# One-hots of a graph network's gather passes: eight 128-column comparisons with a scalar key in place of one of 1024 columns

**Profiler page.** How to read it: one execution, slowest core, us unless ns; L and a number is a source line. 1 busy time by engine, 2 the same in 40 slices (tenths; PEclk the granted TensorE clock), 3 DMA queues, 4 the chain that set the end, 5 groups by cost and what they waited for, 6 DMA issues and landing times. The chain is left out here.

```text
span 9572.4 us, 119109 instructions
## 1 busy us (share of the span) xinstructions
PE 5128.4 (54%) x24437; PEld 4185.3 (44%) x24438; DVE 3889.6 (41%) x7087; ACT 1887.6 (20%) x4458; POOL 5335.7 (56%) x5002
## 2 busy tenths in 40 slices
PE   6544444445554655557333335964585554657562
PEld 1211111445554655544222224954574553656552
DVE  9877776211212221236454545361231245223124
ACT  6400000000000100014333333150131123102010
POOL 5466665677764777745555553017726642771762
PEclk8766666555555555568666666575575567558555
DMA  0011111111112111113111111131141123111113
GB/s 17 7 34 33 36 36 37 21 22 21 22 21 69 21 22 22 21 54 124 27 27 28 28 27 36 38 113 22 21 152 37 20 71 115 21 20 59 22 20 117
DMA packets 339749, 397.28 MB, mean 42 GB/s; under 512 B 159072, under 2 KB 167008, under 8 KB 339360
## 3 DMA queue, kind: packets, MB, share of 16 engines
q1 hardware_dynamic: 189088, 264.64, 8.3%
q0 software_dynamic: 150528, 131.36, 7.5%
HBM read 211.57 MB, written 182.44 MB: 41 GB/s over the span
## 5 line engine op out<-in xcount | busy, mean ns | idle before, releaser
L749 PE MATMUL PS<-work 128*128 x14112 | 3058.8, 422 | 2292.7 <-DVEq L733 936.7
L749 PEld LDWEIGHTS PS<-work 128*128 128x128 f32 x14112 | 3024.6, 332 | 2330.3 <-issue 2330.0
L707 POOL DMA_INDIRECT work<-t_g,work x1568 | 1735.4, 1107 | 818.6 <-issue 468.7
L724 DVE TENSOR_TENSOR work<-iota,key_s 128x1024 f32<-128x1024 f16 x490 | 600.5, 1226 | 2280.8 <-remote 975.4
L707 POOL DMA_INDIRECT work<-t_y,work x784 | 879.9, 1122 | 1044.5 <-DMA work<-idx_d 808.3
L724 DVE TENSOR_TENSOR work<-iota,key_d 128x1024 f32<-128x1024 f16 x392 | 480.6, 1226 | 1978.5 <-remote 1010.9
L707 POOL DMA_INDIRECT work<-t_s,work x784 | 861.0, 1098 | 756.3 <-DMA work<-idx_s 521.1
L766 ACT COPY acc<-PS 128x512 f32 x441 | 258.1, 585 | 4784.0 <-remote 2371.5
L881 PE MATMUL PS<-vmix,work 128*128 128x192 bf16 (+1 forms) x2352 | 491.7, 370 | 707.0 <-issue 451.6
L546 PE MATMUL PS<-work,upper 128*128 128x392 f16 x782 | 367.0, 469 | 641.3 <-DVE work L411 349.6
L853 POOL DMA_INDIRECT work<-t_a,work x392 | 374.1, 954 | 529.4 <-issue 305.2
(11 more groups left out here) (186 smaller groups left out, 5276.4 us busy)
## 6 DMA issues: line engine op xcount, KB each, us to landing
r<-work SPq DMA_DIRECT2D x147, 256.0 KB, 2.3
work<-r SPq DMA_DIRECT2D x147, 256.0 KB, 2.7
work<-t_g,work POOLq DMA_INDIRECT x1568
t_y<-work SPq DMA_DIRECT2D x98, 256.0 KB, 2.0
t_s<-work SPq DMA_DIRECT2D x98, 256.0 KB, 2.0
work<-in_x SPq DMA_DIRECT2D x49, 256.0 KB
t_g<-work SPq DMA_DIRECT2D x49, 256.0 KB
t_g<-work SPq DMA_DIRECT2D x14, 896.0 KB, 5.4
```

The source lines that it names most:

```text
L707: e.indirect_dma_start(out=rows[:, (k * BT + u) * D:(k * BT + u + 1) * D], out_offset=None, in_=q.table, in_offset=bass.IndirectOffsetOnAx ...
L724: nc.vector.tensor_tensor(onehot[w].rearrange("p (u k) -> p u k", u=GS), iota16[:, 0:P].unsqueeze(1).to_broadcast([P, GS, P]), q.key[:, ds ...
L749: ins = nc.tensor.matmul(PS[:, ds(at[GS + u], D)], onehot[w][:, u * P:(u + 1) * P], rows[:, ds(at[u], D)], start=False, stop=True, skip_gr ...
```

**Timings so far.**

| | us |
|---|---|
| measured time, median of 3 | 9563.26 |
| profiled execution, its own time | 9574.41 |
| its span | 9572.4 |
| PE busy | 5128.4 (54%) |
| GpSimd (POOL) busy | 5335.7 (56%) |
| VectorE (DVE) busy | 3889.6 (41%) |
| ScalarE (ACT) busy | 1887.6 (20%) |
| L749, the steps' matmuls, 14112 records | 3058.8 |
| L707, the gathers, 3136 in three groups | 1735.4 + 879.9 + 861.0 |
| L724, the one-hots, 882 in two groups | 600.5 + 480.6 |

**Computes.**

```python
for _ in range(num_layers):              # layer 0; ei holds the edges in both directions
    out_ls.append(cur)
    msg = w[:, None] * cur[row]
    cur = jax.ops.segment_sum(msg, col, num_segments=n)
...
return p.at[idx_i].add(i2)               # layer 1, i2 is a message per edge
...
agg = jax.ops.segment_sum(h[src], dst, num_segments=n)             # layer 2, twice
...
neighbor_sum = jax.ops.segment_sum(x[col], row, num_segments=n)    # layer 3, twice
```

**Patch.** The comparison of a group's 1024 columns with eight keys, each broadcast over 128 columns (a tensor_tensor with two inputs in on-chip memory), becomes eight comparisons of 128 columns, each a tensor_scalar whose scalar is the key of the partition. The last of the eight signals. Inputs stay f16 (the counting row) and f32 (the keys), the output stays f32.

```diff
             def step(g, w):
                 if not (isinstance(g, int) and g < 2 and q.k == 0):
                     e.wait_ge(group_done, q.g0 + g - 1)
-                nc.vector.tensor_tensor(onehot[w].rearrange("p (u k) -> p u k", u=GS),
-                                        iota16[:, 0:P].unsqueeze(1).to_broadcast([P, GS, P]),
-                                        q.key[:, ds(g * GS, GS)].unsqueeze(2).to_broadcast([P, GS, P]),
-                                        ALU.is_equal).then_inc(group_onehots, 1)
+                for u in range(GS):
+                    ins = nc.vector.tensor_scalar(onehot[w][:, u * P:(u + 1) * P], iota16[:, 0:P],
+                                                  q.key[:, ds(g * GS + u, 1)], None, ALU.is_equal)
+                ins.then_inc(group_onehots, 1)
                 batch = e.value_load(step_needs[q.part, ds(g * 2, 1)], min_val=1, max_val=BATCHES)
                 e.wait_ge(landed, batch + q.b0)
```

**Forecast.** GpSimd's gathers were taken to set the pace of the eight gather passes. Of 524 us of hold-up, 75 per cent (390 us) less some 35 us for VectorE gave 355 us saved: 9,210 us, range 9,070 to 9,430.

**Effect.** Change in run time: +4.3%.

The kernel became slower: 9992.27 us (median of 9 runs, 9986.39 to 9999.79) against 9584.68 us (10 runs) on the same chips, a ratio of 1.0432 with a 95% interval of 1.0414 to 1.0450. The forecast was 9,210 us. The granted TensorE clock was 0.50 of full speed in the passes before and after, so the clock has no part in it.

What follows compares the result with a forecast made beforehand.

Steps and rivals of the forecast that it cites:

- one 1024-column comparison makes a gather last 1.88 us in place of 0.94: In the gather passes: VectorE's tensor_tensor of 1.22 us holds GpSimd's gathers up, 524 us over all 3136 gathers.
- the eight small ones would not: In the gather passes: eight tensor_scalar of 128 columns leave GpSimd unhindered, with gathers near 0.95 us throughout.
- VectorE had room for the comparisons themselves: On VectorE, per group: eight comparisons take 2.4 us against 1.22, barely fitting 2.17 us idle; some 35 us lost in all.
- 75 per cent of the 524 us of hold-up would come back: In the eight gather passes: about 390 us return; the rest does not, as GpSimd waits for row buffers where TensorE lags.
- GpSimd sets the pace of the eight gather passes: In the eight gather passes: indirect gathers follow each other 0.30 us apart, and TensorE catches up behind them.
- the small comparisons hold gathers up as well: Rival, gather passes: scalar comparisons into f32 raise the 524 us hold-up to about 900, time about 9,900 us; slower: chance 0.15.

**Why the prediction was wrong.**

**The main cause of the measured outcome.** The comparison of 1024 columns held up about one gather in five, and that was of use. Without it gathers run 1.25 us apart in longer unbroken stretches, and beside them two things go slowly: TensorE's report of a finished group comes up to tens of microseconds late, and VectorE gets through its own short instructions slowly. The run that shows it is the kernel after the change with nothing but a GpSimd instruction of 0.225 us behind each gather, so that gathers start 1.38 us apart: it took 9331.67 us, where the same kernel with an instruction too short to alter the gathers' rate took 9954.57 us and the kernel before 9586.32 us on the same chip. The opposite edit agrees: with the single comparison kept, and only its counting row moved to PSUM so that it no longer holds gathers up (946 ns each in place of 1107), the kernel took 1.024 times the time of before.

**What the prediction had right.** It read that one 1024-column comparison makes a gather last 1.88 us in place of 0.94, and that the eight small ones would not: the mean gather fell from 1107 to 952 ns. It read that VectorE had room for the comparisons themselves: eight of 128 columns took 1.7 us (2.4 were allowed) where 2.17 us were idle beside 1.22 of work, and the pass that has no gathers went from 331 to 333 us. The Trainium skill, "SBUF — State Buffer", section "Who interferes with whom", says that a VectorE instruction with two inputs in SBUF, the on-chip memory, contends with a GpSimd instruction that reads from it, and of such contention that whoever comes first has the shared ports for its whole instruction while the other is blocked. The trace agrees: a gather that started 0.2 us into the comparison, which then had 1.02 us to run, took 1.86 us in place of 0.94, one that started 0.5 us into it 1.54 us, and a gather that was under way when the comparison started took 0.94 us. So does the run with one input in PSUM, with 946 ns. The same section infers that a tensor_tensor doesn't stall GpSimd's making of DMA descriptors; here a tensor_tensor did hold indirect gathers up, and the measurement decides. Eight tensor_tensor of 128 columns, also with two such inputs, left gathers at 955 ns: a hold-up that lasts only as long as a short instruction costs next to nothing.

**The step that failed.** It said that 75 per cent of the 524 us of hold-up would come back, because GpSimd sets the pace of the eight gather passes. That took each engine's time per piece of work as fixed and asked only who is busiest. GpSimd did save 485 us, and the passes went from 603 us on average to 664. GpSimd didn't set the pace even before: 392 gathers at 1107 ns and 0.30 us between them are 552 us, and VectorE waited for rows only 34 us a pass, 29 more than in the pass without gathers. That is some 230 us over the eight passes, about the most that quicker rows alone could give back. The saved time became waiting for room: stops for the indices of the next batch went from 63 to 225.

**Where a pass's time went.** VectorE's records tell for what it waited. The table has us per gather pass, the mean of eight, and in brackets the pass without gathers; the time of a pass runs from its first to its last finished group.

| | before | after | one comparison, row in PSUM | eight, gathers 1.38 us apart |
|---|---|---|---|---|
| pass | 603 (331) | 664 (333) | 650 (331) | 577 (333) |
| VectorE waits for TensorE's report | 354 (126) | 202 (30) | 433 (126) | 152 (30) |
| VectorE waits for rows | 34 (5) | 12 (5) | 7 (5) | 93 (5) |
| VectorE's own instructions and the rest | 213 (199) | 449 (297) | 209 (199) | 330 (297) |

With the single comparison and free gathers, what grew is the wait for TensorE's report. With eight comparisons it did not grow: what grew is the time that VectorE spends on its own instructions, by 236 us a pass where the pass without gathers has 98 us more. The two can't be priced apart from these sums, since a late report isn't seen as a wait while VectorE is still busy. Both shrink when gathers start 1.38 us apart. SyncE reports a batch as landed only after it has sent the indices for the batch four further on, and for that it waits for TensorE's report too. From the landing of a batch's last row to SyncE's report it took 16.0 us on average before the change, 35.1 us after it, and 0.2 us with the pause. That is no cause of the slower kernel, since VectorE waited less for rows after the change than before: it shows how far the quicker gathers had run ahead of where they were needed.

**The kernel before has late reports too.** It has two kinds of stretches. In one, VectorE's comparison came every 3.4 us and held every second gather up, two gathers took 3.4 us, and reports were on time. In the other, VectorE was waiting, nothing held the gathers, they ran 1.25 us apart, and the wait lasted: one-hots started 36 us after the group that they waited for had ended. The prediction took its rows from a stretch of the first kind and read the hold-up as a cost. Late reports are as many before as after (about 80 over 10 us among those on record in either), so the change did not bring them in.

**The rival, the longer sequence of VectorE.** It is real, and by the runs it weighs about as much as the free gathers. The change nearly doubles VectorE's records per group (15.6 to 29.5), and instructions of its sequencer that show about 0.7 us went from 66 to 1038 in the eight gather passes, with none in the pass without gathers. With the single comparison kept and the gathers free there were 28 of them and the kernel was 2.4 per cent slower (1.8 to 3.0). With the single comparison kept and seven one-column comparisons added ahead of it there were 715, and the kernel was 2.0 per cent slower (1.4 to 2.7), though a third of the hold-up was gone there too (1053 ns a gather). With both, as after the change, it was 4.3 per cent slower. The shares aren't isolated more closely than that. Both depend on the rate of the gathers: at 1.38 us eight comparisons took 9331.67 us and the single one 9362.90 us.

**What stays open.** The runs show that beside unbroken gathers TensorE's reports come late and the sequencers of VectorE and SyncE are slow. Which part of the chip they share there was not tried, nor whether a late report means a report held back or a last matmul that ended later than its record says. That it is the rate, and not another property of the longer pause (it reads and writes on-chip memory, where the short one only writes), rests on these two instructions alone. Nor was it tried where between 1.25 and 1.38 us the delay sets in, or whether the pause would help the kernel before.

**The other side, as it was named.** The strongest way to a slower kernel was put as "the small comparisons hold gathers up as well", at 9,900 us. The time came near that by luck, and for the opposite reason.

**What to carry to other kernels.**

When an engine off to the side is held up, ask what it will do once it is free, before the hold-up is booked as a gain: a source of transfers that runs without a break can slow down engines that share no data with it. Look first whether anybody waits for what it delivers: here VectorE waited for rows 34 us of a pass of 603. In the profile, compare the end of the work that is waited for with the start of the waiter; if two engines that wait for the same thing start together long after it was done, the wait isn't for work, and busy times and rates don't explain it. Sum such waits in the fast kernel as well as in the slow one before you call them the cause. Then try to slow the suspect a little before speeding it up: here 0.13 us per gather was worth 6 per cent.

**What the runs showed of the hardware that was not expected.**

- Beside indirect gathers at intervals of 1.25 us, a group's completion was acted on up to 43 us late (in the kernel before; 37 us after the change); at intervals of 1.38 us never over 10 us, by the starts of VectorE's one-hots. In the pass without gathers no start was over 2 us late. The late reports are those of TensorE's matmuls; those of VectorE's one-hots and ScalarE's copies rose with the instruction's end, before and after the change.
- In the same stretches the records of single register instructions of VectorE and SyncE show about 0.7 us in place of 0.02 to 0.3, and run late against what the instructions did. VectorE had 1038 of them in the kernel with eight comparisons, 294 with the pause, none in the pass without gathers.
- A tensor_tensor of 1024 columns held a gather that started within its 1.22 us for about 0.1 us less than what it still had to run (1.86 us in place of 0.94 at 0.2 us into it), and one that was already under way not at all; eight of 128 columns, 0.28 us each, left gathers at 955 ns, and one of 1024 columns with one input in PSUM at 946.
- A memset of 0.126 us behind each gather did not alter the interval of 1.25 us; a tensor_scalar of 0.225 us made it 1.38. A part of the 0.30 us between two gathers is free for another GpSimd instruction.
